# Head 5 of tile 3 added to head 4 by an accumulating DMA, with new engine orders, PSUM banks and fillers

## The diff under test

Head 5 of tile 3 was added to head 4 by one GpSimd instruction (`add_more(3, 5)`); now it is a tenth `merge`, an accumulating DMA that GpSimd issues between merges (2, 1) and (2, 2). `SUMMED` of tile 3 changes its order. The orders of all four engines, the bank of nearly every product, and the places of the fillers (20 before, 24 after) are new. The work of TensorE apart from the fillers, of ScalarE and of VectorE is the same.

```diff
@@ -50,13 +50,13 @@
 
 PAIRED = [7, 7, 6, 6]
 OUTER = [[7], [7], [6, 7], [6, 7]]
-ALONE = [[4, 5, 6], [4, 5, 6], [4, 5, 3], [4]]
-MORE = [[], [], [], [5]]
-SUMMED = [[2, 3, 1, 0], [3, 0, 2, 1], [2, 1, 0], [3, 0, 2, 1]]
+ALONE = [[4, 5, 6], [4, 5, 6], [4, 5, 3], [4, 5]]
+MORE = [[], [], [], []]
+SUMMED = [[2, 3, 1, 0], [3, 0, 2, 1], [2, 1, 0], [3, 2, 1, 0]]
 GATHERS = [1, 1, 2, 3]
 OUT_ORDER = [0, 2, 1, 3]
 TOTAL = -1
-MERGES = {0: [(4, 5), (4, 6), (4, TOTAL)], 1: [(4, 5), (4, 6), (4, TOTAL)], 2: [(4, 5), (4, 3), (4, 7)]}
+MERGES = {0: [(4, 5), (4, 6), (4, TOTAL)], 1: [(4, 5), (4, 6), (4, TOTAL)], 2: [(4, 5), (4, 3), (4, 7)], 3: [(4, 5)]}
 LIFTED = [(2, 0), (2, 1), (3, 0), (3, 1)]
 KEEP_WARM = {
-    ('attn', 3): 1, ('heads', 2, 1): 1, ('heads', 3, 0): 1, ('hidden', 2, 1): 1, ('kv', 0): 2, ('kv', 1): 1,
-    ('norm', 2): 1, ('pairs', 0, 4): 1, ('pairs', 1, 0): 1, ('pairs', 1, 2): 1, ('pairs', 2, 4): 1, ('proj', 1): 1,
-    ('proj', 3): 1, ('q', 0): 2, ('scores', 1, 0): 1, ('simsT', 2, 1): 1, ('y', 0): 2,
+    ('heads', 2, 0): 2, ('hidden', 2, 0): 1, ('hidden', 2, 1): 1, ('hidden', 3, 1): 1, ('kv', 0): 2, ('kv', 1): 1,
+    ('norm', 0): 1, ('pairs', 1, 5): 1, ('pairs', 3, 3): 1, ('proj', 3): 1, ('scores', 0, 1): 2,
+    ('scores', 1, 0): 3, ('sims', 3): 2, ('simsT', 0, 0): 1, ('simsT', 0, 1): 1, ('simsT', 1, 1): 1, ('y', 0): 1,
+    ('y', 2): 1,
 }
 
 SLOTS = BANKS // 2
...
@@ the bank of each product in PSUM (PLACES), all new, cut to its first lines
-    ('attn', 0): 4, ('attn', 1): 0, ('attn', 2): 6, ('attn', 3): 3, ('attnT', 0): 4, ('attnT', 1): 7,
+    ('attn', 0): 5, ('attn', 1): 1, ('attn', 2): 7, ('attn', 3): 6, ('attnT', 0): 1, ('attnT', 1): 1,
...
@@ order of TensorE
-            warm_up(); project_kv(1); project_kv(0); turn_y(0); project_q(0); turn_y(1); score(0); turn_y(2)
-            project_q(1); score(1); turn_scores(0, 0); project_q(2); turn_scores(0, 1); fold_keys(0); attend(0, 0)
-            attend(0, 1); turn_scores(1, 0); turn_heads(0, 0); turn_heads(0, 1); turn_scores(1, 1); score(2)
-            turn_y(3); turn_attn(0); fold_keys(1); project_out(0); attend(1, 0); project_q(3); attend(1, 1)
-            turn_fold(); score(3); turn_norm(0); turn_heads(1, 1); turn_heads(1, 0); turn_scores(2, 1)
-            similarities(0); attend(2, 1); turn_attn(1); turn_scores(2, 0); project_out(1); turn_scores(3, 1)
-            turn_scores(3, 0); attend(2, 0); turn_heads(2, 1); turn_sims(0, 1); attend(3, 0); turn_heads(2, 0)
-            attend(3, 1); turn_sims(0, 0); turn_norm(1); turn_attn(2); similarities(1); project_out(2); pair(0, 5)
-            pair(0, 4); turn_heads(3, 1); turn_heads(3, 0); lower(0, 5); turn_norm(2); lower(0, 4); hidden(0, 0)
-            turn_attn(3); similarities(2); pair(0, 6); hidden(2, 0); turn_sims(1, 0); pair(0, 2); turn_sims(1, 1)
-            lower(0, 6); hidden(1, 0); pair(0, 3); project_out(3); lower(0, 2); pair(1, 5); hidden(0, 1); pair(1, 4)
-            lower(0, 3); lower(1, 5); turn_norm(3); lower(1, 4); pair(0, 1); similarities(3); hidden(2, 1)
-            lower(0, 1); pair(0, 0); pair(1, 6); hidden(3, 0); turn_sims(2, 0); lower(0, 0); lower(1, 6)
-            turn_sims(2, 1); turn_sims(3, 1); hidden(1, 1); pair(1, 3); pair(1, 0); pair(2, 5); lower(1, 3)
-            pair(1, 2); lower(1, 0); pair(2, 2); lower(2, 5); lower(1, 2); pair(2, 4); pair(1, 1); lower(2, 2)
-            lower(2, 4); pair(2, 3); lower(1, 1); pair(2, 1); hidden(3, 1); lower(2, 3); pair(3, 5); lower(2, 1)
-            turn_sims(3, 0); pair(2, 0); gather(0, 1, 4); gather(0, 0, 4); pair(3, 4); mix(0, 1); lower(2, 0)
-            lower(3, 5); mix(0, 0); lower(3, 4); pair(3, 3); pair(3, 2); gather(1, 1, 4); gather(1, 0, 4); pair(3, 0)
-            lower(3, 3); lower(3, 2); mix(1, 0); lower(3, 0); pair(3, 1); mix(1, 1); gather(3, 1, 4)
-            gather(2, 0, TOTAL); lower(3, 1); gather(2, 1, TOTAL); gather(2, 0, 4); gather(2, 1, 4); gather(3, 0, 4)
-            gather(3, 0, 7); gather(3, 1, 7); mix(2, 1); gather(3, 0, TOTAL); gather(3, 1, TOTAL); mix(2, 0)
+            warm_up(); project_kv(0); project_kv(1); turn_y(0); project_q(0); turn_y(1); score(0); turn_y(2)
+            project_q(1); score(1); turn_scores(0, 1); turn_scores(0, 0); project_q(2); turn_y(3); attend(0, 1)
+            attend(0, 0); fold_keys(0); turn_heads(0, 1); turn_heads(0, 0); score(2); project_q(3); turn_attn(0)
+            fold_keys(1); turn_scores(1, 1); project_out(0); score(3); turn_scores(1, 0); turn_fold()
+            turn_scores(2, 1); turn_norm(0); attend(1, 1); attend(1, 0); similarities(0); turn_heads(1, 1)
+            turn_heads(1, 0); turn_scores(2, 0); turn_scores(3, 0); attend(2, 1); turn_attn(1); turn_scores(3, 1)
+            attend(2, 0); turn_sims(0, 1); turn_heads(2, 1); project_out(1); attend(3, 1); turn_sims(0, 0)
+            turn_heads(2, 0); attend(3, 0); hidden(0, 0); turn_attn(2); turn_norm(1); pair(0, 5); turn_heads(3, 0)
+            turn_heads(3, 1); pair(0, 4); similarities(1); project_out(2); turn_attn(3); lower(0, 5); lower(0, 4)
+            hidden(1, 0); pair(0, 6); project_out(3); turn_norm(2); pair(0, 2); lower(0, 6); similarities(2)
+            lower(0, 2); turn_sims(1, 1); turn_sims(1, 0); pair(0, 3); pair(1, 5); hidden(2, 0); hidden(1, 1)
+            lower(1, 5); lower(0, 3); pair(1, 4); turn_norm(3); pair(0, 1); turn_sims(2, 1); lower(1, 4)
+            hidden(0, 1); pair(1, 6); lower(0, 1); pair(1, 3); similarities(3); turn_sims(2, 0); lower(1, 6)
+            pair(2, 5); lower(1, 3); hidden(2, 1); pair(0, 0); lower(2, 5); pair(2, 2); turn_sims(3, 1)
+            turn_sims(3, 0); lower(0, 0); pair(1, 0); hidden(3, 0); lower(2, 2); pair(2, 4); lower(1, 0); pair(1, 2)
+            lower(2, 4); pair(1, 1); lower(1, 2); pair(2, 3); hidden(3, 1); lower(1, 1); pair(2, 1); lower(2, 3)
+            gather(0, 1, 4); gather(0, 0, 4); lower(2, 1); pair(2, 0); pair(3, 5); mix(0, 1); pair(3, 4); lower(2, 0)
+            lower(3, 5); mix(0, 0); lower(3, 4); pair(3, 3); gather(1, 1, 4); gather(1, 0, 4); pair(3, 2); pair(3, 1)
+            gather(2, 0, TOTAL); lower(3, 3); lower(3, 2); mix(1, 0); mix(1, 1); pair(3, 0); lower(3, 1)
+            gather(3, 0, 4); gather(2, 1, TOTAL); gather(3, 1, 4); lower(3, 0); gather(3, 0, 7); gather(3, 1, 7)
+            gather(2, 1, 4); gather(2, 0, 4); gather(3, 1, TOTAL); gather(3, 0, TOTAL); mix(2, 1); mix(2, 0)
             mix(3, 0); mix(3, 1)
...
@@ order of ScalarE, its last lines
-            gelu(1, 1); find_below(1, 3); find_below(1, 0); find_below(2, 5); find_below(1, 2); find_below(2, 2)
-            keep(2, 5); find_below(2, 4); find_below(1, 1); keep(2, 4); find_below(2, 3); find_below(2, 1)
-            keep(2, 3); gelu(3, 1); copy_simsT(3, 0); find_below(2, 0); find_below(3, 5); find_below(3, 4)
-            keep(3, 5); keep(3, 4); find_below(3, 3); find_below(3, 2); find_below(3, 0); find_below(3, 1)
...
+            find_below(1, 2); keep(2, 4); find_below(1, 1); find_below(2, 3); gelu(3, 1); find_below(2, 1)
+            keep(2, 3); find_below(2, 0); find_below(3, 5); find_below(3, 4); keep(3, 5); keep(3, 4)
+            find_below(3, 3); find_below(3, 2); find_below(3, 1); find_below(3, 0)
...
@@ order of GpSimd
-            set_up(); root_in(0); add_bias(0); add_bias(3); set_up_bias(); root_in(1); round_spread(); add_bias(1)
-            add_bias(2); root_attended(0); shift_raw(2, 1); shift_raw(2, 0); shift_raw(3, 1); shift_raw(3, 0)
-            split(0); root_attended(1); pair_few(0, 1); pair_cands(0, 1); pair_cands(0, 0); pair_few(0, 0)
-            root_attended(2); split(1); pair_few(1, 1); outer(0, 7); pair_few(1, 0); pair_cands(1, 1); pair_few(2, 1)
-            pair_cands(2, 1); merge(0, 0); resume(0, 7); root_attended(3); pair_cands(1, 0); outer(1, 7)
-            pair_few(2, 0); merge(0, 1); split(2); split(3); pair_cands(2, 0); resume(1, 7); merge(1, 0); outer(2, 6)
-            pair_few(3, 0); pair_few(3, 1); merge(0, 2); merge(1, 1); pair_cands(3, 1); merge(2, 0); pair_cands(3, 0)
-            merge(1, 2); outer(2, 7); merge(2, 1); outer(3, 6); resume(2, 7); resume(2, 6); merge(2, 2)
-            add_more(3, 5); outer(3, 7); resume(3, 7); resume(3, 6)
+            root_in(0); set_up(); root_in(1); set_up_bias(); add_bias(1); add_bias(3); round_spread(); add_bias(0)
+            shift_raw(2, 1); root_attended(0); shift_raw(2, 0); shift_raw(3, 0); add_bias(2); shift_raw(3, 1)
+            split(0); pair_few(0, 1); pair_cands(0, 1); root_attended(1); pair_few(0, 0); outer(0, 7)
+            pair_cands(0, 0); root_attended(2); split(1); pair_few(1, 1); pair_cands(1, 1); outer(1, 7)
+            pair_few(1, 0); pair_cands(1, 0); root_attended(3); split(2); merge(0, 0); pair_few(2, 0); pair_few(2, 1)
+            pair_cands(2, 1); merge(1, 0); merge(0, 1); pair_cands(2, 0); split(3); merge(1, 1); outer(2, 6)
+            pair_few(3, 1); resume(1, 7); resume(0, 7); merge(0, 2); pair_few(3, 0); pair_cands(3, 1); merge(2, 0)
```

(62 more changed lines are left out.)

10 lines of the change are left out of this document (added).

## The computation

```python
# x: (16, 256, 128); ctx: (16, 64, 128); 16 attention heads; 8 routing heads, 32 keys a side, top 16, 1024 experts
y = layernorm(x)
x1 = x + attention(y, ctx, ctx) @ W_O.T + b_O
xn = layernorm(x1); xn = xn * rsqrt(mean(xn * xn) + 1e-5) * norm_w
q = (xn @ wq).reshape(B, T, 8, 2, 128)
sim = einsum('bthpd,hkpd->pbthk', q, keys)
s1, i1 = top_k(sim[0], 16); s2, i2 = top_k(sim[1], 16)
scores = (s1[..., :, None] + s2[..., None, :]).reshape(B, T, 8, 256)
final, pk = top_k(scores, 16)                      # the 16 best pairs of a head, of all 32 x 32
hidden = gelu(einsum('btd,bthkd->bthk', xn, expert_down[final_idx])) * relu(final)
out = x1 + einsum('bthk,bthkd->btd', hidden, expert_up[final_idx])
```

## Baseline

| | us |
|---|---|
| median of 3 runs | 94.36 |
| lowest, highest | 92.09, 95.19 |
| the profiled execution | 92.87 |
| its span, slowest core (4) | 90.9 |
| spans of the eight cores | 89.0 to 90.9 |
| busy: PE, DVE, ACT, POOL | 81.9, 73.8, 64.8, 60.1 |

### One profiled run, no edit

One profiled execution on the slowest core, in us unless ns is written; L12 is line 12 of the kernel. 1 busy time (PEld: TensorE's weight loads), 2 busy tenths in 40 slices (PEclk: granted clock), 3 DMA queues, 4 the chain that ended last, 5 costly groups with the idle time before them and its releaser, 6 DMA issues.

```text
span 90.9 us, 1958 instructions; the slowest of 8 cores (89.0 to 90.9 us)
## 1 busy us (share of the span) xinstructions
PE 81.9 (90%) x569; PEld 55.0 (60%) x569; DVE 73.8 (81%) x306; ACT 64.8 (71%) x109; POOL 60.1 (66%) x124
## 2 busy tenths in 40 slices
PE   4998599999998999997989999979999998779990
...
DVE  1276996557495999999999999998999999949931
ACT  2313235796989999999999999999999897400000
POOL 2138008038899999999999999997599912990000
PEclk9999957999999999999999999999999999999999
DMA  0989998000000000000470931949999980740011
...
DMA packets 3577, 8.76 MB, mean 96 GB/s; under 512 B 368, under 2 KB 1776, under 8 KB 3440
## 3 DMA queue, kind: packets, MB, share of 16 engines
...
## 4 chain that ended last, share of the span: by engine, by line
POOL 36%; PE 22%; issue 14%; DVE 13%; DMA 10%; ACT 3%; POOLq 0%; ACTq 0%
DMA probsT<-kept 7%; POOL probsT L818 6%; PE psum L525 5%; POOL few L764 5%; POOL cands L764 4%; PE psum L538 4%; DMA for_kv<-in_for_kv 3%; PE psum L417 3%; POOL cands L783 3%; DVE sorted L946 3%; POOL probsT L829 3%; POOL next_best L781 3%; POOL sims_hl L755 3%; PE psum L404 2%; POOL cands L789 2%
## 5 line engine op out<-in xcount | busy, mean ns | idle before, releaser
L682 ACT ACTIVATE below<-psum,cut 128x1024 bf16<-128x1024 f32 x26 | 28.4, 1176 | 1.5 <-PE psum L496 1.5
L496 PE MATMUL psum<-spread,simsT 128*128 128x512 f32 x52 | 18.9, 458 | 1.3 <-ACT kept L687 0.6
L1006 DVE SCALAR_TENSOR_TENSOR scores<-psum,scores 128x1024 f32<-128x1024 f32 x15 | 18.3, 1219 | 0.6 <-PE psum L506 0.5
L506 PE MATMUL psum<-below,below_ident 128*128 128x512 bf16 x52 | 15.1, 382 | 1.2 <-ACT below L682 0.8
L496 PEld LDWEIGHTS psum<-spread,simsT 128*128 128x128 f32 x52 | 8.7, 189 | 5.6 <-ACT kept L687 1.5
L486 PEld LDWEIGHTS psum<-xnT,downT 128*128 128x128 f32 x64 | 8.1, 191 | 1.8 <-ACT geluT L676 1.0
L486 PE MATMUL psum<-xnT,downT 128*128 128x128 f32 x64 | 8.7, 279 | 0.1
L796 POOL TENSOR_TENSOR scores<-sims 128x1024 f32<-128x1024 f32 x4 | 8.5, 2115 | 0.0
L538 PEld LDWEIGHTS psum<-up,geluT 128*128 128x128 f32 x64 | 7.8, 191 | 0.8 <-DVE geluT L1014 0.6
L538 PE MATMUL psum<-up,geluT 128*128 128x128 f32 x64 | 8.2, 276 | 0.0
L818 POOL DMA_DIRECT2D probsT<-kept x5 | 4.6, 927 | 5.0 <-DMA probsT<-kept 3.5
(11 more groups left out here) (105 smaller groups left out, 184.2 us busy)
## 6 DMA issues: line engine op xcount, KB each, us to landing
...
```

What stands on the lines that cost most here:

```text
L496: mm = pe.matmul(ps[:, s * BANK:(s + 1) * BANK], simsT[:, t, h, :], spread[:, s * BANK:(s + 1) * BANK], start=True, stop=False, skip_group ...
L506: mm = pe.matmul(bank(b + s), below_ident[:], below[:, b // 2, s * BANK:(s + 1) * BANK], start=False, stop=True, skip_group_check=True)
L682: nc.scalar.activation(below[:, p.bank // 2, :], p.ps[:], ACT.Relu, scale=-1.0, bias=cut[:, t, h:h + 1]).then_inc(below_ready[p.bank // 2], 1)
L1006: ins = nc.vector.scalar_tensor_tensor(total, p.ps[:], 0.0, total, ALU.max, ALU.add)
```

## Forecast, written ahead of the run

ScalarE, PE and VectorE fill the middle; merge(2, 2)'s landing and PE's work behind it bound the end. Swap 0.5 to 1.0 us off, fillers up to 1.6 back, middle nearly nothing: about 0.9 us less, 93.4 us, range 91.6 to 95.4.

## On the chip

Run time went down by 1.0%.

The changed kernel takes 91.94 us in the median of 20 runs (90.86 to 95.04). The kernel before, measured again beside it to 20 runs, takes 92.95 us (92.00 to 95.19), so the 94.36 us of the first three runs was a high draw. The ratio is 0.990 with a 95% interval of 0.987 to 0.993: about 0.9 us faster, clear of noise and inside 2%.

A forecast was written before the change was run, and what follows sets the result against it.

The forecast's parts named there:

- the swap of the addition: Tail: 2.66 us GpSimd addition replaced by a DMA issue and a transfer of 4.5 to 6.3 us; 0.5 to 1.0 us gained.
- the new orders: Saturated middle, 30 to 70 us: reordering taken at -0.8 to +1 us, net nearly nothing.
- GpSimd's saving: Tail: without the 2.66 us addition but with an issue of about 0.9 us, GpSimd reaches outer(3, 7) about 1.8 us earlier.
- this sum: End: merge(2, 2) lands at about 82, then about 2.0 + 3.6 + 0.3 us; end near 88 to 88.5 against 88.99.
- The missing term: First 30 us: the prediction gave no effect there; its term for new orders covered only the saturated middle.
- The feared loss: 60 to 70 us: added transfer shares busy DMA engines, last merge lands 2 to 3 us later; 96.3 us, slower chance 0.19.
- Four more fillers: Mostly in early waits: four fillers of 0.39 us each can take back up to 1.6 us.

## Afterwards

### Why the prediction was right, and where it missed

**The size and the side.** The prediction was a gain of about 0.9 us, within 2%, at 93.4 us with a range of 91.6 to 95.4. Measured were 91.94 us and a ratio of 0.990 (0.987 to 0.993), a gain of about 0.9 us. The absolute figure was 1.5 us too high since it started from the 94.36 us of three runs; over 20 runs the kernel before takes 92.95 us. That the 0.9 us agree is in part luck: the prediction had 0.5 to 1.0 us for the swap of the addition and nothing for the new orders, while in the profiled executions the last finish of the median core came 1.5 us earlier, 0.5 to 0.65 us of it outside the swap and the tail that uses it, and that of the slowest core, which sets the time, only 0.64 us.

**The main cause.** Head 5 of tile 3 is no longer added by GpSimd in 2.66 us just ahead of outer(3, 7), the last array that GpSimd forms, in a tail where TensorE, VectorE and GpSimd wait on each other, and the orders around it use the time. With the addition put back on GpSimd in the changed kernel, and nothing else, outer(3, 7) started 2.4 us and the last finish 2.3 us later on the median core, and the kernel took 1.016 times (0.998 to 1.033) the kernel before, where the changed one takes 0.990. So the new orders alone win nothing (last finish at 88.59 against 87.81 before); with the DMA they do.

**GpSimd's saving.** The prediction put it at 1.8 us, the addition of 2.66 us less an issue of about 0.9 us. It was more: from the issue of merge(2, 2), the last accumulating DMA of tile 2, to outer(3, 7) it is 0.56 us instead of 2.93, so 2.4 us. The added issue falls into a time in which GpSimd waits for merge(2, 1) to land, and costs nothing there.

**What bounds the end.** The prediction took the DMA to be worth 0.5 to 1.0 us at the end, with merge(2, 2) landing near 82 and four gathers, four mixes and finish behind it. In the changed kernel the end of the slowest core came where this sum put it (finish ends at 88.35, 88 to 88.5 was forecast), but the landing didn't bound it: the transfer went out at 76.48, took 4.9 us, and TensorE came to those gathers at 82.52, 1.1 us after the landing, without a wait. Its own list was the bound. In the old order the landing did bind. With the swap alone in the kernel before, outer(3, 7) started 2.15 us earlier and the last finish only 0.2 us, because TensorE, freed of its 1.0 us wait for the addition, then waited 0.56 us for merge(2, 2), which landed at 80.72 on core 2, and seven gathers and four mixes stood behind that. With TensorE's last gathers and mixes reordered too, and VectorE's add_kept(3, 1) ahead of gate(2, 1), the last finish came 0.8 us earlier (ratio 0.993, 0.988 to 0.998), in the predicted 0.5 to 1.0. So the swap needs an order of the tail that uses it.

**The new orders ahead of the tail.** The prediction gave the new orders from 30 to 70 us net nothing and had no term at all for the first 30 us, which are new as well. The missing term is the step that failed. ScalarE, full in both kernels from 30 to 66 us, enters that stretch some 0.4 us further on in its list, and keeps this lead. In the timelines of core 2, before and then after:

```profile
29.77 0.60 ACT L660 ACTIVATE sims_hl<-psum 128x448 fp32r<-128x448 f32 x1
30.19 0.67 ACT L653 ACTIVATE sims<-psum 128x512 f32<-128x512 f32 x1
30.75 2.12 ACT L682 ACTIVATE below<-psum,cut 128x1024 bf16<-128x1024 f32 x2
```

```profile
28.76 0.63 ACT L677 ACTIVATE geluT<-psum 128x512 f32<-128x512 f32 x1
...
29.88 2.12 ACT L683 ACTIVATE below<-psum,cut 128x1024 bf16<-128x1024 f32 x2
```

The first cut starts 0.9 us earlier, but not all of it is lead: before, two copies (0.98 us up to the cut) stand ahead of it that the changed list has behind it, and the changed list has one gelu (0.48 us to the next start) ahead that was behind. That leaves 0.4 us. At keep(3, 5), where both lists have the same instructions behind them, the median core is again 0.4 us ahead (70.00 against 70.41). So the middle gave ScalarE nothing, as the prediction had it. TensorE comes to its first gather of tile 1 0.4 us earlier too (72.11 against 72.53). Order, banks and fillers of the first 30 us are all new, and which of them gives the lead is open. It is read from traces and not tested: exchanging those 30 us between the kernels made both 4% slower through a new stall at the seam, and delaying ScalarE at 27 us gave 0.995 (0.991 to 1.000), with the loss on the cores on which one transfer was long.

Keep(2, 4) gains more than ScalarE's lead, for in the new list find_below(1, 1), 1.1 us, stands behind it and copy_simsT(3, 0), 0.5 us, ahead of it. In the timelines of core 2, ScalarE then GpSimd, first before and then after:

```profile
62.27 1.09 ACT L687 ACTIVATE probsT<-psum 128x1024 f32<-128x1024 f32 x1
```

```profile
63.65 0.89 POOL L818 DMA_DIRECT2D probsT<-kept  x1 [1.48 <-ACT probsT L687]
...
69.08 1.14 POOL L818 DMA_DIRECT2D probsT<-kept  x1
...
75.70 0.87 POOL L818 DMA_DIRECT2D probsT<-kept  x1 [3.54 <-DMA probsT<-kept]
```

```profile
61.25 1.09 ACT L688 ACTIVATE probsT<-psum 128x1024 f32<-128x1024 f32 x1
```

```profile
62.64 0.89 POOL L819 DMA_DIRECT2D probsT<-kept  x1 [0.95 <-ACT probsT L688]
...
68.10 1.07 POOL L819 DMA_DIRECT2D probsT<-kept  x1
...
74.91 0.86 POOL L819 DMA_DIRECT2D probsT<-kept  x1 [1.56 <-DMA probsT<-kept]
```

Keep(2, 4) starts at 61.25 instead of 62.27. GpSimd, idle 1.48 us for it before, issues merge(2, 0) 1.0 us earlier, and merges (2, 1) and (2, 2) follow 1.0 and 0.8 us earlier. With find_below(1, 1) put back ahead of keep(2, 4), everything else as changed, the last finish came 1.55 us later and the ratio rose from 0.990 to 0.997 (0.993 to 1.002). But it was not the merges of tile 2 that TensorE then waited for. It waited 1.11 us for the PSUM bank that keep(2, 4) frees, and on some cores 0.22 to 0.56 us more for merge(1, 2), which GpSimd issues behind merge(2, 0). The run shows that this order needs keep(2, 4) early. It doesn't say how much the early keep(2, 4) is worth in the old order.

**The feared loss.** The strongest way to be slower was that the added 512 KB hold up the merges of tile 2 on DMA engines that are busy already, and the last of them lands 2 to 3 us later. A small part of this came true: the last of them took 5.3 us from issue to landing (median of the cores) and 4.6 us with the added merge left out, and head 5 of tile 3 with it; the engines' busy share from 70 to 80 us on core 4 was 1.00 with it, 0.77 without and 0.67 in the kernel before. But it cost nothing: without it merge(2, 2) went out no earlier (75.22 against 74.91) and the last finish came no earlier (86.78 against 86.34), since TensorE comes to that array 0.6 us after it has landed. The Trainium skill, in "DMA: Bandwidth & Descriptors", section "Anatomy of one DMA — SWDGE (gpsimd) path", fits a transfer issued by GpSimd as 2.0 us plus its bytes over 436e3 a microsecond; for 512 KB that is an estimate of 3.2 us. The traces put the fastest of these accumulating transfers at 4.5 us from issue to landing, and the measurement decides.

**Four more fillers.** They were to take back up to 1.6 us. No such cost shows: PE is busy 81.2 us in all against 81.9. What each of them costs was not tried.

**What bears on the size.** Swap and tail give 0.8 to 1.0 us of the 1.5 us by which the last finish of the median core moved in the two profiled executions. Of the other 0.5 to 0.65 us the lead from before the tail gives 0.3 to 0.5, and a further change in the order of the tail 0.2. The device times of 20 runs each say 0.9 us in all, and they go by the slowest core. The new orders have a tight place that the old ones lack: on core 2 merge(1, 2) lands 0.2 us before TensorE's gather of it (0.8 us in the kernel before). On the slowest core of the changed kernel this transfer took 5.8 us instead of 4.5 to 4.7, and TensorE waited 1.19 us. The same wait, 0.8 to 1.4 us, shows on one core with the addition put back, on one with the merge left out, and on four with ScalarE delayed. Why the transfer is longer on some cores, and how often it is in runs without a profile, stays open.
